# Another order of the steps in a software-pipelined body of four fused graph networks

## The diff under test

`ORDER` is another permutation of the same pairs; the banks of the fills follow from it by their place in the list. Two waits of TensorE, in the steps `s2` and `att`, move into `fill`, which leaves out the wait for the bank's former content where the awaited product is the same signal.

```diff
 ORDER = [
-    ("stats2", 0),
-    ("gates", 0), ("ax", 0), ("tanhc", 0), ("stats2", 1), ("norm2", 0), ("ax", 1), ("h1", 0), ("hout", 0), ("rest", 0),
-    ("gates", 1), ("norm2", 1), ("tanhc", 1), ("hout", 1), ("x2T", 0), ("h1", 1), ("s1", 0), ("x2T", 1),
-    ("s1", 1), ("wh", 0), ("rest", 1),
-    ("gates", 2), ("tanhc", 2), ("hout", 2), ("wh", 1), ("s2", 0), ("s2", 1), ("ah1", 0), ("lrelu", 0),
-    ("inputs", 3), ("rowmax", 0), ("lrelu", 1),
-    ("gates", 3), ("tanhc", 3), ("hout", 3), ("expo", 0), ("h2a", 0), ("rest", 3), ("rowmax", 1), ("h2b", 0),
-    ("gates", 4), ("ah1", 1), ("tanhc", 4), ("hout", 4), ("expo", 1), ("inputs", 5), ("z", 0),
-    ("gates", 5), ("tanhc", 5), ("hout", 5), ("pT", 0), ("pT", 1), ("h2a", 1), ("inputs", 6),
-    ("gates", 6), ("att", 0), ("tanhc", 6), ("hout", 6), ("rest", 6), ("stats3", 0), ("att", 1), ("h2b", 1),
-    ("gates", 7), ("stats3", 1), ("oz", 0), ("tanhc", 7), ("hout", 7), ("z", 1), ("stats1", 0), ("norm3", 0),
-    ("norm3", 1), ("inputs", 8), ("norm1", 0),
-    ("gates", 8), ("tanhc", 8), ("oz", 1), ("hout", 8), ("stats1", 1), ("agg", 0), ("gax", 0), ("agg", 1),
-    ("inputs", 9),
-    ("gates", 9), ("tanhc", 9), ("norm1", 1), ("gh", 0), ("hout", 9), ("stat", 0), ("inputs", 10),
-    ("gates", 10), ("tanhc", 10), ("hout", 10), ("gax", 1), ("stat", 1), ("gh", 1), ("gah", 0), ("gah", 1),
-    ("backT", 0), ("gx", 0), ("backT", 1), ("gx", 1),
+    ("stats2", 0), ("ax", 0), ("gates", 0), ("ax", 1), ("hout", 0), ("tanhc", 0), ("stats2", 1), ("h1", 0),
+    ("gates", 1), ("norm2", 0), ("rest", 0), ("tanhc", 1), ("hout", 1), ("s1", 0), ("h1", 1), ("ah1", 0),
+    ("norm2", 1), ("x2T", 0), ("rest", 1), ("gates", 2), ("tanhc", 2), ("wh", 0), ("s1", 1), ("h2a", 0),
+    ("hout", 2), ("s2", 0), ("inputs", 3), ("gates", 3), ("tanhc", 3), ("lrelu", 0), ("hout", 3), ("h2b", 0),
+    ("x2T", 1), ("rowmax", 0), ("ah1", 1), ("rest", 3), ("gates", 4), ("s2", 1), ("tanhc", 4), ("hout", 4),
+    ("z", 0), ("expo", 0), ("wh", 1), ("lrelu", 1), ("rowmax", 1), ("inputs", 5), ("gates", 5), ("pT", 0),
+    ("tanhc", 5), ("hout", 5), ("expo", 1), ("h2a", 1), ("att", 0), ("inputs", 6), ("stats3", 0), ("gates", 6),
+    ("pT", 1), ("tanhc", 6), ("hout", 6), ("h2b", 1), ("rest", 6), ("att", 1), ("oz", 0), ("gates", 7),
+    ("stats1", 0), ("stats3", 1), ("tanhc", 7), ("hout", 7), ("z", 1), ("norm1", 0), ("norm3", 0), ("inputs", 8),
+    ("gates", 8), ("oz", 1), ("hout", 8), ("norm3", 1), ("stats1", 1), ("tanhc", 8), ("agg", 0), ("gax", 0),
+    ("inputs", 9), ("gates", 9), ("agg", 1), ("gh", 0), ("norm1", 1), ("hout", 9), ("tanhc", 9), ("stat", 0),
+    ("inputs", 10), ("gax", 1), ("gates", 10), ("gh", 1), ("tanhc", 10), ("hout", 10), ("stat", 1), ("gah", 0),
+    ("gah", 1), ("backT", 0), ("backT", 1), ("gx", 0), ("gx", 1),
 ]
...
-            def fill(step, h, t, j=0):
+            def fill(step, h, t, j=0, needs=None):
 
                 f = (step, h, j)
                 before = fill_before(f, t)
+                if needs:
+                    half = h
+                    if before and before[0][0] == needs and before[1] is t:
+                        half, before = max(h, before[0][1]), None
+                    pe.wait_ge(ready[PRODUCT[needs]], half_number(step, t, half) + 1)
...
-                    pe.wait_ge(ready["u"], n + 1)
-                    o = per_batch(fill(step, h, t))
+                    o = per_batch(fill(step, h, t, needs="x2T"))
...
-                    pe.wait_ge(ready["wh"], n + 1)
-                    o = per_batch(fill(step, h, t))
+                    o = per_batch(fill(step, h, t, needs="wh"))
```

## What the kernel has to compute

```python
x = _layernorm(x + L0(x, adj, adj, W1, W2, W3))      # 3 graph convolutions with adj*adj, relu between
x = _layernorm(x + L1(x, adj, Wg0, bg0, Wg1, bg1, Wih, Whh, bih, bhh))
x = _layernorm(x + L2(x, adj, W, a))                 # masked softmax attention
x = _layernorm(x + L3(x, adj, W1, b1, g1, be1, W2, b2, g2, be2))   # batchnorm over all rows
# L0
h = relu(adj2 @ (x @ W1)); h = relu(adj2 @ (h @ W2)); out = adj2 @ (h @ W3)
# L1
h = relu(adj @ (x @ Wg0 + bg0)); h = relu(adj @ (h @ Wg1 + bg1))
for p in range(1, 5):
    nw = 128 // p
    wins = h[:, :nw * p, :].reshape(128 * nw, p, 128)
    last = lstm_last(Wih[p-1], Whh[p-1], bih[p-1], bhh[p-1], wins)   # p steps of an LSTM
    h = h.at[:, arange(nw) * p + (p - 1), :].set(last.reshape(128, nw, 128))
```

## Where the time went without the edit

| | us |
|---|---|
| median of 3 runs (1514.92 to 1516.38) | 1515.15 |
| the profiled execution | 1516.19 |
| its span | 1514.4 |
| TensorE matmul busy (share of the span) | 1405.8 (93%) |
| VectorE busy | 1114.0 (74%) |
| ScalarE busy | 959.7 (63%) |
| GpSimd busy | 286.6 (19%) |

### Profiler output for the unedited kernel

One profiled execution on the slowest core, in us unless ns is written; L12 is line 12 of the kernel. 1 busy time (PEld: TensorE's weight loads), 2 busy tenths in 40 slices (PEclk: granted clock), 3 DMA queues, 4 the chain that ended last, 5 costly groups with the idle time before them and its releaser, 6 DMA issues.

```text
span 1514.4 us, 28134 instructions
## 1 busy us (share of the span) xinstructions
PE 1405.8 (93%) x8824; PEld 1221.0 (81%) x8824; DVE 1114.0 (74%) x3539; ACT 959.7 (63%) x2013; POOL 286.6 (19%) x477
## 2 busy tenths in 40 slices
PE   7898999999999999999999999999999999766987
PEld 6787989889897979898988989797989898654455
DVE  4457686868777786768686877878676868685778
ACT  4456666665667566666666575656676665645868
POOL 0111110202121212112021212121211202010057
PEclk9999999999999999999999999999999999887999
DMA  3000010101010000001010101000000100053424
GB/s 107 15 8 8 7 36 1 43 0 42 0 40 2 28 14 21 21 0 42 0 42 0 42 0 35 7 28 14 19 22 0 42 0 28 0 189 131 153 98 153
DMA packets 29801, 54.30 MB, mean 36 GB/s; under 512 B 3386, under 2 KB 4676, under 8 KB 29636
## 3 DMA queue, kind: packets, MB, share of 16 engines
q1 hardware_dynamic: 29764, 53.84, 10.5%
HBM read 28.66 MB, written 25.17 MB: 36 GB/s over the span
## 4 chain that ended last, share of the span: by engine, by line
PE 81%; DVE 9%; ACT 7%; issue 2%; POOL 0%; ACTq 0%; DMA 0%; DVEq 0%; SPq 0%; POOLq 0%
PE G L790 29%; PE F L678 12%; PE F L689 7%; PE F L865 4%; PE F L666 4%; PE F L781 3%; PE F L749 2%; PE F L774 2%; PE F L716 2%; PE F L699 2%; PE F L693 2%; PE F L768 2%; PE F L709 2%; DVE x L1119 1%; DVE lnst L1108 1%
## 5 line engine op out<-in xcount | busy, mean ns | idle before, releaser
L942 ACT ACTIVATE G<-G,gbias 128x512 f32<-128x512 f32 (+2 forms) x448 | 240.0, 536 | 147.8 <-PE G L790 147.5
L790 PE MATMUL G<-XW,wih 128*128 128x256 f32 (+2 forms) x1584 | 293.6, 324 | 9.0 <-DVE XW L1248 6.7
L790 PEld LDWEIGHTS G<-XW,wih 128*128 128x128 f32 x1584 | 242.7, 191 | 28.5 <-DVE XW L1248 7.8
L578 POOL TENSOR_TENSOR XW<-H,XW 128x256 fp32r<-128x256 f32 (+1 forms) x112 | 99.0, 904 | 674.4 <-ACT XW L950 674.4
L790 PE MATMUL G<-hs,whh 128*128 128x256 f32 (+2 forms) x1152 | 204.7, 313 | 0.4 <-DVE hs L1253 0.2
L678 PE MATMUL F<-y2T,w 128*128 128x512 f32 x768 | 186.4, 395 | 3.6 <-DVE y2T L1131 3.6
L790 PEld LDWEIGHTS G<-hs,whh 128*128 128x128 f32 x1152 | 172.3, 189 | 9.2 <-DVE hs L1253 0.7
L678 PEld LDWEIGHTS F<-y2T,w 128*128 128x128 f32 x768 | 142.0, 188 | 33.2 <-DVE wg L1083 2.6
L955 ACT ACTIVATE tanhc<-cell 128x512 f32<-128x512 f32 (+2 forms) x176 | 90.3, 513 | 88.6 <-DVE cell L1231 78.9
L1225 DVE SCALAR_TENSOR_TENSOR gact<-G,gact 128x512 f32<-128x512 f32 (+2 forms) x96 | 47.4, 494 | 118.4 <-ACT gact L942 118.4
L689 PEld LDWEIGHTS F<-w,h2T 128*128 128x128 f32 x1024 | 118.5, 192 | 8.4 <-DVE x L1204 5.3
(11 more groups left out here) (181 smaller groups left out, 2830.9 us busy)
## 6 DMA issues: line engine op xcount, KB each, us to landing
xin<-in_x SPq DMA_DIRECT2D x32, 256.0 KB, 2.7
x_dram<-x SPq DMA_DIRECT2D x32, 256.0 KB, 2.0
hpre_dram<-E SPq DMA_DIRECT2D x32, 256.0 KB, 2.0
X<-hpre_dram SPq DMA_DIRECT2D x8, 1024.0 KB, 9.3
X<-x_dram SPq DMA_DIRECT2D x8, 1024.0 KB, 5.6
out_rows<-fin SPq DMA_DIRECT2D x32, 256.0 KB, 2.0
AGG<-in_l_wihT SPq DMA_DIRECT2D x1, 1024.0 KB, 7.2
AGG<-in_l_whhT SPq DMA_DIRECT2D x1, 768.0 KB, 7.6
```

What stands on the lines that cost most here:

```text
L578: pool.tensor_tensor(dst[LO], src, dst[HI].bitcast(fp32), ALU.subtract).then_inc(xr_lo, 1)
L790: i = mm(o, weights[:, a, g * D:(g + 1) * D], data[d], start=first and (a, d) == PASSES[0], stop=last and (a, d) == PASSES[-1], skip_group ...
L942: act.activation(gact[:, 0:width] if g == GATE_G else G[:, g, 0:width], G[:, g, 0:width], ACT.Tanh, bias=gbias[:, p - 1, g:g + 1], scale=1 ...
```

## Forecast, written ahead of the run

The prediction took TensorE to bound the loop over units, busy 576 of 600 us. From 1515 us it took 45 us for four removed waits and added 8 us for new short ones: 1478 us, range 1461 to 1502.

## Timing with the edit

Run time went down by 4.9%.

| | before | after |
|---|---|---|
| median us | 1515.04 (4 runs, 1513.98 to 1516.38) | 1439.95 (4 runs, 1438.16 to 1444.33) |
| ratio | | 0.9507 (95% interval 0.9494 to 0.952) |
| profiled execution / its span | 1516.19 / 1514.4 | 1438.16 / 1436.4 |
| TensorE busy (share of the span) | 1405.8 (93%) | 1380.1 (96%) |
| VectorE busy | 1114.0 (74%) | 1130.6 (79%) |

The kernel became 75.1 us faster, 4.9%. This is more than TensorE had idle time to give in the four waits of the earlier trace rows, 50.7 us in the whole run.

A forecast was written before the change was run, and what follows sets the result against it.

The forecast's parts named there:

- the four waits: TensorE's waits at wh (20.8 us), x2T (15.0), h1 (9.0) and slot 1's output gate (5.9), nearly all expected to go.
- What can shrink or grow is TensorE's idle time: In the loop over units, matmuls, evictions and transfers stay alike, so only TensorE's idle 24 us of 600 can change.
- 8 us for new short waits: Allowance for the refilled stretches between LSTM slots, whose slack was unknown: 0.5 us a body in 16 bodies.
- The worry: Stretches between LSTM slots lose filling products, and VectorE has s1 1 and an eviction ahead of hout 2; 8 us allowed.
- the strongest way to the other side: Evictions and normalisations ahead of tanhc and hout delay LSTM state: 62 us lost for 50.7 gained, about 1526 us; slower 0.09.
- ax 0 ahead of gates 0: Reordering at the body's start, meant against h1's wait behind the split of y1, 9.0 us in the whole run.
- wh behind gates 2: Gates 2's nine matmuls between x2T 0 and wh 0 were to remove wh's wait for x2T's eviction, 20.8 us a run.
- The 3.89 us for the nine matmuls of gates 2: Length taken for the products placed between x2T 0 and wh 0 to cover wh's wait, seen as 1.48 us.

## Review

### Why the prediction was right or wrong

The prediction said 1478 us (1461 to 1502); the kernel took 1439.95. The direction and the four waits that go were right, the size was not: 37 us were forecast, 75.1 measured, and the time lies below the range.

**The main cause of the outcome.** Four waits of TensorE a body, between gates 0 and the wh product, are gone, and in their place came only 0.34 us of waiting ahead of gates 2. A body fell from 82.10 to 77.85 us, 14 times. The four waits cost 4.03 us a body by start times, that is by how much later than usual the next matmuls began; other waits, each too short to be listed, gave 0.56 us more. With the changed order up to gates 5 and the old one behind it a body took 78.18 us; with the old order up to gates 3 and the new one behind it, 82.33.

**"What can shrink or grow is TensorE's idle time", 24 us of 600, and of it 45 us in the run for four waits: right in kind, wrong in size.** This is the step that failed most. Of 50.7 us listed for the four in the whole run, 41.4 went, so the count was good; the price was not. The prediction took the listed idle time, 2.98 us in a loop body, as the cost of the waits. They cost 4.03, since each hid 0.19 to 0.33 us more behind the modelled end of the matmul ahead of it, where it passed for busy time. The weight loads' waits showed all of it, 44.3 us in 11 bodies. The missing 1.05 us a body are 15 us over 14 bodies. Putting back single steps agrees: with ax 0 alone put back, 1.08 us were listed a body and 1.42 lost.

**What the sum had no term for.** The first and last bodies gained 16.5 us (3.2, 5.4 and 7.9). The prediction took the whole-run totals of four waits and left out others of the filling and draining bodies, among them single ones of 4 to 5 us: one for E fell from 5.0 to 0.4 us, one for XW from 4.3 to 2.5. Of the four, two waits of x2T near the end stayed, 8.3 us. The fall of the clock in one body, 1.6 us, went too, and the 0.56 us a body of unlisted waits, 8 us over 14 bodies.

**"8 us for new short waits" in the LSTM chain: about 5 came, and were outweighed.** No wait is listed between 300 and 1200 us, but the weight loads of the changed kernel show a new one for XW ahead of gates 2, 3.8 us in 11 bodies. The worry was well founded, and the strongest way to the other side as well. With the steps ahead of gates 3 respaced but half 1's attention left there, the kernel took 1505.15 us: TensorE's old waits were nearly gone, and a body was still 3.7 us longer than in the changed kernel, with waits for VectorE in their place. Swapping two neighbours in that list, hout 2 and x2T 1, made it 1479.93. In the list without the swap VectorE stood 2.33 us for x2T 1 while slot 2's tanh was there, and hs began 3.68 us behind the cell. The changed list keeps x2T 1 out of there. Only s1 1 and an eviction, for which VectorE did not have to wait, stand between slot 2's cell and its hout, and hs begins 2.04 us behind the cell:

```profile
524.72 0.68 DVE L1221 SCALAR_TENSOR_TENSOR cell<-G,gact 128x512 f32<-128x512 f32 x1
...
526.76 0.68 DVE L1252 SCALAR_TENSOR_TENSOR hs<-G,tanhc 128x512 fp32r<-128x512 f32 x1
```

The changed list also fills the stretch ahead of gates 3 with h2a 0 of the second layer and leaves x2T 1, s2 1 and wh 1 to slots 3 and 4. Which of these moves brings the last 1.8 us, from 79.94 to 78.18, was not taken apart.

**The step-by-step reasons.** ax 0 ahead of gates 0 was rightly named, with less than half of its worth: the prediction had 9.0 us for the wait of h1, and with ax 0 alone put back the kernel took 1461.62 us, 21.7 more, as gates 0 also waited for its input xl, 0.6 us a body. wh behind gates 2 was right, but its wait was misread as that for an eviction. By the code and the times of one body it was VectorE that had to read the shared PSUM bank: the eviction had ended at 633.86, VectorE's read ended at 635.77, and wh began at 635.93. With wh put back behind x2T, in a bank of its own, it waited 0.74 us, not 1.48, and the kernel took 1454.33 us, 14.4 more. The bank alone was not changed in any run. The 3.89 us for the nine matmuls of gates 2 came from the one body in which the granted clock fell to 0.50; the usual 2.32 us cover the wait as well, so this slip did not touch the sum.

### What to carry to other kernels

Before pricing a wait of a dense TensorE stream, take it from the start times or from the weight loads, not from the idle time between matmuls: here 4.03 us for 2.98 listed. When one list orders all in-order engines, a step costs what stands behind it on the engine that waits. Keep a step that waits for another engine from standing ahead of the link of a serial chain: one such swap was worth 25 us here. Test each respacing for where the gain comes back. A wait's row names the engine that ended last; check it against the code, bank handovers above all.

### What the runs showed of the hardware that was not expected

The granted clock of TensorE fell to 0.50, 1.2 of 2.4 GHz, for some 3 us behind gaps of 0.3 to 1.5 us, in one body of 14, with the same gaps in all (0.73, 0.50 and 0.92 in the three stretches of 2 us from 636 to 642 us). The kernel with the old order up to gates 3 and the new one behind it had three such bodies (83.9 us, the others 82.3); in the first of them the granted clock was 0.69 from 305 to 310 us:

```profile
305.00:310.00 5.00, 5.00 (x21) 4.12 (x21) 1.81 (x11) 3.63 (x7) 0.74 (x1) 0.69 0.00 0
```

Short waits thus cost a little by the clock too, 1.6 us a fall. Why it fell in these bodies and not in the others, which have the same steps and waits, stays open.
